# One comparison for both row one-hots, degrees one tile later, key-value sums held in PSUM, an early expert split, and zero products, in a graph, attention and expert layer

## What was changed

It has six parts. (1) In the adjacency loop the two `tensor_scalar` comparisons of a pair become one `tensor_tensor` of 2 x 320 with both inputs broadcast, and the sources are kept as f16. (2) `kvT` stays in PSUM: two products with zeros open the banks, eight rounds accumulate, two small ones close them, and ScalarE and VectorE copy one half each at the end. (3) In the features block the first tile's degree is multiplied after the first features product, each further degree one tile later, with second buffers of `h_b`, `sum_hi`, `sum_lo` and `pdeg`; the bias is loaded first. (4) The first aggregate waits for the last tile's low part later. (5) In `experts` the first four weight chunks are split ahead of the first tile's rows. (6) Products with zeros run on TensorE: 18 before the first turn of x, 10 after it, and 14 at the end of `mix_share_and_route`.

```diff
+def keep_busy(pe, scr, bank, n):
+    for _ in range(n):
+        pe.matmul(bank[:, 0:HALF], scr["zero"][:, 0:P], scr["zero"][:, :].unsqueeze(1).to_broadcast([P, 4, P]), start=True, stop=True)
...
-                if m:
-                    add_kv(m - 1)
...
-            add_kv(C - 1)
+            dve.wait_ge(kv_mm, C)
+            nc.vector.tensor_copy(kvT[:, half(1)], bank[7][:, :])
...
-                pe.wait_ge(kv_added, 2 * m + 2)
+                zero = scr["zero"]
+                if m == 0:
+                    for h in range(2):
+                        pe.matmul(bank[6 + h][:, :], zero[:, :], zero[:, :].unsqueeze(1).to_broadcast([P, 4, P]), start=True, stop=False)
...
             pe.wait_ge(scr["go"], 1)
+            keep_busy(pe, scr, bank[7], 18)
             turn_x(0)
+            keep_busy(pe, scr, bank[7], 10)
...
-        masked = sb("p2_masked", [EC, NCH], F32)
+        masked = sb("p2_masked", [EC, NCH], F16)
...
-                        for j in range(2):
-                            i = nc.vector.tensor_scalar(pick(row, at, j), nodes[:, :], masked2[:, bass.ds(p, 1), j], None, ALU.is_equal)
-                        i.then_inc(hot_ready, 1)
+                        both = [EC, 2, FOLD]
+                        nc.vector.tensor_tensor(row[:, bass.ds(at, 1), :, :].rearrange("p o j i -> p (o j) i"), nodes[:, :].unsqueeze(1).to_broadcast(both),
+                                                masked2[:, bass.ds(p, 1), :].rearrange("p o j -> p (o j)").unsqueeze(2).to_broadcast(both), ALU.is_equal).then_inc(hot_ready, 1)
...
+            sp.dma_start(bias[:, :], io["gb"].to_broadcast([T, D])).then_inc(bias_in, 16)
             load_degree(0)
-            sp.dma_start(bias[:, :], io["gb"].to_broadcast([T, D])).then_inc(bias_in, 16)
             sp.wait_ge(sum_done, 1)
             load_degree(1)
...
+            degree_sum(0, 0)
+            dve.wait_ge(bias_in, 16)
+            with dve.Fori(0, NT // 2 - 1) as i:
                 for b in range(2):
-                    tile(2 * i + b, b)
+                    add_bias(2 * i + b, b)
+                    degree_sum(2 * i + b + 1, 1 - b)
+                    scale(2 * i + b, b)
...
-            degree(0)
             features(1, 1, first=True)
-            degree(1)
-            with pe.Fori(1, NT // 2) as i:
+            degree(0, 0)
+            with pe.Fori(1, NT // 2 - 1) as i:
                 for b in range(2):
                     features(2 * i + b, b)
-                    degree(2 * i + b)
+                    degree(2 * i + (b - 1), 1 - b)
...
             down(first + 3)
+            keep_busy(pe, scr, pgu1, 14)
...
+            split_gu(0, range(C // 2))
             x_high(0)
-            split_gu(0)
+            split_gu(0, range(C // 2, C))
```

More of the change, by code:

```diff
@@ L199, in project_kv @@
         t_mm, t_hi_done, t_lo_done = sem("p1_t_mm"), sem("p1_t_hi_done"), sem("p1_t_lo_done")
-        kv_mm, kv_added = sem("p1_kv_mm"), sem("p1_kv_added")
+        kv_mm = sem("p1_kv_mm")
         edges_in, iotas, edge_step, inside_ready, counted = sem("p1_edges_in"), sem("p1_iotas"), sem("p1_edge_step"), sem("p1_inside_ready"), sem("p1_counted")
@@ L315, in _ @@
                     mirror_high(m + 4)
+            act.wait_ge(kv_mm, C)
+            nc.scalar.copy(kvT[:, half(0)], bank[6][:, :])
         @block.vector
@@ L361, in t_low @@
                     nc.vector.tensor_tensor(t_lo[:, m % 2, half(h)], bank[2 * (m % 2) + h][:, :], t_hi[:, m % 2, half(h)].bitcast(F32), ALU.subtract).then_inc(t_lo_done, 1)
[L363 to L370, removed]
             norm_stats(0, 0)
@@ L520, in products @@
                 pe.wait_ge(k_lo_done, m + 1)
-                pe.wait_ge(kv_added, 2 * m + 2)
+                zero = scr["zero"]
+                if m == 0:
+                    for h in range(2):
+                        pe.matmul(bank[6 + h][:, :], zero[:, :], zero[:, :].unsqueeze(1).to_broadcast([P, 4, P]), start=True, stop=False)
                 for j in range(C):
-                    i = mm3(pe, bank[6 + j // 4][:, tile(j % 4)], t_hi[:, m % 2, tile(j)], t_lo[:, m % 2, tile(j)], k_hi[:, m % 2, tile(j)], k_lo[:, m % 2, tile(j)], True, True)
+                    i = mm3(pe, bank[6 + j // 4][:, tile(j % 4)], t_hi[:, m % 2, tile(j)], t_lo[:, m % 2, tile(j)], k_hi[:, m % 2, tile(j)], k_lo[:, m % 2, tile(j)], False, False)
+                if m == C - 1:
+                    for h in range(2):
+                        i = pe.matmul(bank[6 + h][:, 0:2], zero[:, :], zero[:, 0:2], start=False, stop=True)
                 i.then_inc(kv_mm, 1)
             pe.wait_ge(scr["go"], 1)
+            keep_busy(pe, scr, bank[7], 18)
             turn_x(0)
+            keep_busy(pe, scr, bank[7], 10)
             for t in range(NT):
@@ L1061, in features_and_aggregate @@
         at_hi = sb("p4_at_hi", [T, 2, NT * T], F32R)
-        bias, h_b = sb("p4_bias", [T, D], F32), sb("p4_h_b", [T, D], F32)
+        bias, h_b = sb("p4_bias", [T, D], F32), sb("p4_h_b", [T, 2, D], F32)
         x1 = sb("p4_x1", [T, 2, D], F32)
@@ L1065, in features_and_aggregate @@
         deg_part, deg_low, deg_sum = (sb(f"p4_deg_{n}", [T, T], F32) for n in ("part", "low", "sum"))
-        sum_hi, sum_lo = sb("p4_sum_hi", [T, T], F32R), sb("p4_sum_lo", [T, T], F32R)
+        sum_hi, sum_lo = sb("p4_sum_hi", [T, 2, T], F32R), sb("p4_sum_lo", [T, 2, T], F32R)
         part_done, low_zero = sem("p4_part"), sem("p4_low_zero")
@@ L1071, in features_and_aggregate @@
         ph = scr["ph"] + [ps(f"p4_h{b}", [T, HALF]) for b in range(2, 4)]
-        pdeg = ps("p4_deg", [T, 2])
+        pdeg = [ps(f"p4_deg{b}", [T, 2]) for b in range(2)]
         pagg = [ps(f"p4_agg{h}", [T, HALF]) for h in range(2)]
@@ L1147, in _, with degree_high, tile @@
             carrier = Carrier(nc, scr, act, "scalar")
-            def degree_high(t):
+            def degree_high(t, b):
                 hold(carrier, sum_done, t + 1)
-                nc.scalar.copy(sum_hi[:, :], deg_sum[:, :]).then_inc(sum_hi_done, 1)
+                nc.scalar.copy(sum_hi[:, b, :], deg_sum[:, :]).then_inc(sum_hi_done, 1)
             def root(t):
-                hold(carrier, deg_ready, t + 2)
+                hold(carrier, deg_ready, t + 3)
                 nc.scalar.activation(small[:, 1:2], small[:, 0:1], ACT.Sqrt).then_inc(root_ready, 1)
-            def tile(t):
+            def tile(t, b):
+                hold(carrier, dinv_ready, t + 1)
                 for h in range(2):
-                    hold(carrier, hb_done, 2 * t + h + 5)
                     nc.scalar.activation(hs_hi[:, bass.ds(t, 1), h * HALF:(h + 1) * HALF].rearrange("p o n -> p (o n)"),
-                                         h_b[:, h * HALF:(h + 1) * HALF], ACT.Copy, scale=dinv[:, bass.ds(t, 1)]).then_inc(hi_done, 1)
-            with act.Fori(0, NT) as t:
-                degree_high(t)
+                                         h_b[:, b, h * HALF:(h + 1) * HALF], ACT.Copy, scale=dinv[:, bass.ds(t, 1)]).then_inc(hi_done, 1)
+            degree_high(0, 0)
+            with act.Fori(0, NT // 2 - 1) as i:
+                for b in range(2):
+                    degree_high(2 * i + b + 1, 1 - b)
+                    root(2 * i + b)
+                    tile(2 * i + b, b)
+            degree_high(NT - 1, 1)
+            for t in range(NT - 2, NT):
                 root(t)
-                tile(t)
+                tile(t, t % 2)
             act.wait_ge(h_mm, 2 * NT)
@@ L1173, in _ @@
             nc.vector.memset(ones[:, :].bitcast(F32), 1.0).then_inc(ones_ready, 1)
-            dve.wait_ge(bias_in, 16)
             nc.vector.memset(deg_low[:, :], 0.0).then_inc(low_zero, 1)
@@ L1179, in _, with degree_sum @@
             by_node = lambda x: x[:, :].bitcast(F32).rearrange("p (j i) -> p i j", i=T)
-            def tile(t, b):
+            def degree_sum(t, b):
                 dve.wait_ge(deg_in, 16 * t + 16)
@@ L1190, in tile, with add_bias, scale @@
                 dve.wait_ge(sum_hi_done, t + 1)
-                nc.vector.tensor_tensor(sum_lo[:, :], deg_sum[:, :], sum_hi[:, :].bitcast(F32), ALU.subtract).then_inc(sum_lo_done, 1)
+                nc.vector.tensor_tensor(sum_lo[:, b, :], deg_sum[:, :], sum_hi[:, b, :].bitcast(F32), ALU.subtract).then_inc(sum_lo_done, 1)
+            def add_bias(t, b):
+                for h in range(2):
+                    at = slice(h * HALF, (h + 1) * HALF)
+                    dve.wait_ge(h_mm, 2 * t + h + 1)
+                    nc.vector.tensor_tensor(h_b[:, b, at], ph[2 * b + h][:, :], bias[:, at], ALU.add).then_inc(hb_done, 1)
+            def scale(t, b):
                 dve.wait_ge(deg_mm, t + 1)
-                nc.vector.tensor_copy(small[:, 0:1], pdeg[:, 0:1]).then_inc(deg_ready, 1)
+                nc.vector.tensor_copy(small[:, 0:1], pdeg[b][:, 0:1]).then_inc(deg_ready, 1)
                 dve.wait_ge(root_ready, t + 1)
@@ L1200, in tile @@
                     at = slice(h * HALF, (h + 1) * HALF)
[L1201 to L1204, removed]
```

(49 more changed lines are left out.)

## The program it belongs to

```python
xn = layernorm(x)
# graph part: h = xn W^T + b; self edges added; deg counts the edges of a row
# out[r] = sum over edges (r, c) of deg[r]^-0.5 * deg[c]^-0.5 * h[c]
# mixing part, no softmax: kv = k^T v per head, attn = (q kv) / 8, then W_o
x = x + gnn(xn, edges, W, b) + mix(xn, W_q, W_k, W_v, W_o)
# 8 experts, the best 4 of a row by router softmax, weights renormalised,
# down(silu(gate) * up) of width 512, plus one shared expert of width 256
x = x + ffn(layernorm(x))
```

## The kernel as it stood

| | |
|---|---|
| median of 3 runs | 1698.44 us (1695.91 to 1699.75) |
| profiled execution, its own time | 1700.57 us |
| its span | 1698.8 us |
| mean granted TensorE clock | 0.965 |
| TensorE matmul / weight load busy | 1570.3 us (92%) / 1275.2 us (75%) |
| VectorE / ScalarE / GpSimd busy | 754.0 / 461.2 / 227.1 us |

### One profiled run, no edit

How to read it: one execution, slowest core, us unless ns; L and a number is a source line. 1 busy time by engine, 2 the same in 40 slices (tenths; PEclk the granted TensorE clock), 3 DMA queues, 4 the chain that set the end, 5 groups by cost and what they waited for, 6 DMA issues and landing times. The chain is left out here.

```text
span 1698.8 us, 22618 instructions
## 1 busy us (share of the span) xinstructions
PE 1570.3 (92%) x7374; PEld 1275.2 (75%) x7375; DVE 754.0 (44%) x1631; ACT 461.2 (27%) x888; POOL 227.1 (13%) x440
## 2 busy tenths in 40 slices
PE   6999948887699999999997999999999999999996
PEld 5878826664588787877775888888888888888884
DVE  8456955444466234545556133241424333152421
ACT  3331114222122201133334132231323232141411
POOL 3211100000000000000000112221221212222221
PEclk9999958997899999999998999999999999999998
DMA  7501141333345656222255235262544354252222
GB/s 285 190 25 38 38 173 56 94 107 139 120 156 201 245 188 237 87 103 109 75 199 210 50 86 175 57 203 60 149 113 148 110 146 121 56 191 62 56 56 55
DMA packets 77902, 211.04 MB, mean 124 GB/s; under 512 B 7032, under 2 KB 30328, under 8 KB 77840
## 3 DMA queue, kind: packets, MB, share of 16 engines
q1 hardware_dynamic: 63696, 160.88, 26.7%
q0 software_dynamic: 14144, 49.36, 13.0%
HBM read 152.76 MB, written 59.51 MB: 125 GB/s over the span
## 5 line engine op out<-in xcount | busy, mean ns | idle before, releaser
L2081 DVE TENSOR_TENSOR p_a<-p_sg,p_u 128x512 f32<-128x512 f32 x43 | 29.6, 688 | 342.5 <-PE p_u L117 342.5
L115 PE MATMUL p_y<-p_d_hi,p_aT_lo 128*128 128x512 f32 x364 | 147.3, 405 | 1.9 <-DVE p_aT_lo L2091 1.4
L115 PE MATMUL p_g<-p_gu_hi,p_xT_lo 128*128 128x512 f32 x344 | 140.5, 408 | 5.1 <-DVE p_gu_lo L2065 3.1
L117 PE MATMUL p_y<-p_d_hi,p_aT_hi 128*128 128x512 f32 x364 | 142.7, 392 | 0.0
L116 PE MATMUL p_y<-p_d_lo,p_aT_hi 128*128 128x512 f32 x364 | 142.3, 391 | 0.0
L117 PE MATMUL p_g<-p_gu_hi,p_xT_hi 128*128 128x512 f32 x344 | 135.5, 394 | 0.0
L116 PE MATMUL p_g<-p_gu_lo,p_xT_hi 128*128 128x512 f32 x344 | 135.1, 393 | 0.0
L117 PE MATMUL p_u<-p_gu_hi,p_xT_hi 128*128 128x512 f32 x344 | 134.0, 389 | 0.0
L116 PE MATMUL p_u<-p_gu_lo,p_xT_hi 128*128 128x512 f32 x344 | 133.9, 389 | 0.0
L115 PE MATMUL p_u<-p_gu_hi,p_xT_lo 128*128 128x512 f32 x344 | 133.9, 389 | 0.0
L77 ACT COPY spare<-spare 1x1 f32<-1x1 f32 x126 | 23.8, 189 | 348.2 <-PE p_g L117 164.0
(11 more groups left out here) (380 smaller groups left out, 3452.7 us busy)
## 6 DMA issues: line engine op xcount, KB each, us to landing
gu_raw<-in_gate_up SPq DMA_DIRECT2D x64, 512.0 KB, 6.2
d_raw<-in_down SPq DMA_DIRECT2D x32, 512.0 KB, 6.8
p_x<-in_x SPq DMA_DIRECT2D x20, 512.0 KB, 5.3
xT_hi_ring<-xT_hi SPq DMA_DIRECT2D x20, 512.0 KB, 3.7
xT_lo_ring<-xT_lo SPq DMA_DIRECT2D x20, 512.0 KB, 4.6
AT_hi<-p_hi SPq DMA_DIRECT2D x10, 640.0 KB, 3.3
p_deg_at<-AT_hi SPq DMA_DIRECT2D x10, 640.0 KB, 4.0
p_at_hi<-AT_hi SPq DMA_DIRECT2D x10, 640.0 KB, 4.7
```

The lines of the kernel that those rows point to most:

```text
L115: pe.matmul(out, lhs_lo, rhs_hi, start=start, stop=False)
L117: return pe.matmul(out, lhs_hi, rhs_hi, start=False, stop=stop)
L2081: nc.vector.tensor_tensor(a[:, :], sg[:, :], pu[:, :], ALU.mult).then_inc(a_done, 1)
```

## Measured

Change in run time: -1.1%.

The changed kernel took 1679.37 us (median of 4 runs, 1673.64 to 1683.98) against 1697.99 us before (4 runs). The ratio is 0.9889, with a 95% interval of 0.9855 to 0.9924: 18.6 us faster. The profiled execution is the slowest of the four (1683.98 us); it has a span of 1682.2 us against 1698.8 us, 16.6 us less, at the same mean clock of 0.965.

What follows compares the result with a forecast made beforehand. TensorE was taken to set the end nearly everywhere. Features -10, key-value sums -6.5, experts -3, start zeros -1.5 and comparison -1 us sum to -22 us from 1697.99 us: 1676 us, range 1668 to 1686.

Steps and rivals of the forecast that it cites:

- The features: Features block start: first features product moves into TensorE's 12.2 us hole, some 3 us of waiting return for x; -10 us.
- The key-value sums: Last key-value rounds: without VectorE's additions the 4.3 us wait and the half-clock round nearly vanish; -6.5 us.
- The experts: First gate product of the experts: four chunks split beforehand and a warmer clock; -3 us.
- the zeros close the block later: End of the block before the experts: zero products close it later, eating part of the experts' gain; no size given.
- The start: Start of the kernel: zero products on TensorE there give -1.5 us.
- The comparison: Adjacency pairs: one merged comparison, estimated at 0.86 us, replaces two making 1.0 us a pair; -1 us.
- The fear that it would cost 23 us: Adjacency, 88 pairs: longer comparison adds 0.26 us, still pays whole issue; half other gains lost, 1711 us; slower 0.03.

## Review

### Why the prediction was right on the time, and wrong in some of its parts

The forecast was 1676 us, 1668 to 1686, and the kernel took 1679.37 us, 18.6 us less than before, where 22 us less were forecast. That is in part luck. In the traces the parts for the features, the experts and the comparison gave 8.9 us less than forecast, and the parts for the key-value sums and the start made up 4.3 us of it.

**The main cause.** TensorE lost two long waits, together with the half-clock stretch that came behind one of them. Adding the key-value sums in PSUM instead of on VectorE took away a wait of 4.3 us and let the last 24 products run in 2.7 us instead of 5.4 us. With VectorE's additions put back alone, the kernel took 1685.48 us, and the stretch from the seventh of the eight rounds to the start of the adjacency went from 8.6 back to 16.0 us. Starting the second tile's features ahead of the first degree took away a hole of 11.8 us. With the features block put back alone, the kernel took 1687.98 us, and the stretch from its first features product to the mixing product behind the block went from 219.9 to 225.3 us.

**The features: a term of the sum mis-sized.** I counted 10 us, having taken off 3 us for the load of the next x; the block gave 5.6 us. The next tile's x is loaded only behind the first degree sum. TensorE stood 3.7 us there, about as I had allowed, but I had not priced what follows: the granted clock fell to a mean of 0.81 in the third tile's features, 13.4 us instead of 11.0. So the load cost 6.1 us, not 3. With that load issued ahead of the sum, the hole and the slow tile both went, the stretch fell to 213.9 us and the kernel to 1672.86 us. A smaller part is a hole of 2.3 us that stays ahead of the second tile's features, where the block opens, and that I had not counted; no run takes it away.

**The key-value sums: right, and a little small.** I counted 6.5 us for the wait, the half-clock round and the last additions; that stretch gave 7.4 us. The mechanism was the one I gave, VectorE earlier in every round: in the kernel before, it came to the last round's low part at 215.4 us and to the addition that TensorE waited for at 216.6 us; in the changed kernel it made that low part at 208.6 us. A further 1.7 us in the first blocks of the adjacency also hang on this part, which I had not foreseen. VectorE makes the first block's eight pairs at 0.74 us each in the changed kernel and at 0.90 us with the additions put back, by the same instruction, and starts them 0.5 us later; so it ends them 1.7 us later, and the second block, whose pairs take 0.74 us in both, starts 1.7 us later. Why its pace depends on what ran before is open; no run isolates it.

**The experts: wrong in sign.** I counted 3 us for splitting four weight chunks early and for a warmer clock; the stretch from the first turn of x to the second lost 0.8 us. The step that failed is the early split: it was to be done before the first rows arrive. But the block opens 5.0 us after the last shared down product, 0.8 us after the first tile's rows have landed, so the four splits of 3.9 us stand in front of the rows' own split. With the split put behind the rows again and the zero products kept, the stretch from the first turn to the first up product took 12.8 us instead of 14.4, and the kernel 1674.99 us. I also feared that the zeros close the block later: without them the next one opened just as late (5.0 us), so they do not.

**The start: twice what I counted.** I put 1.5 us on the zero products at the start; the stage from the start of the kernel to the first Gram-times-value product became 3.2 us shorter. The first turn of x, in the kernel before, in the changed kernel, and in the one with VectorE's additions put back (start us, us, instruction):

```profile
10.96 1.94 PE L482 MATMUL p_b<-ident,p_x 128*128 128x128 f32 x8 [10.96 <-DVE p_x L338]
```

```profile
10.75 1.09 PE L482 MATMUL p_b<-ident,p_x 128*128 128x128 f32 x8 [2.73 <-DVE p_x L347]
```

```profile
11.08 1.97 PE L489 MATMUL p_b<-ident,p_x 128*128 128x128 f32 x8 [2.28 <-DVE p_x L345]
```

The first turn takes 1.09 us instead of 1.94 us, and the second turn begins 1.05 us earlier. The first nine products of 512 columns behind the second turn start 0.23 us apart instead of 0.43 us, which shortens the stretch up to the third turn from 5.5 to 4.1 us. The gain isn't steady: in the third kernel the zeros ran too, but the first turn was as slow as before and the stage only 2.0 us shorter. No run takes the zero products away alone, so this term rests on the traces. The Trainium skill ("TensorE: Matmul & The Clock Gate", Part 1) says that "the default state is throttled, and activity releases the throttle"; the traces agree, as in the changed kernel the zero products themselves start 0.43 us apart at first and 0.22 us apart from the tenth on.

**The comparison: the price was right, the gain not.** I estimated 0.86 us for the merged operation; it took 0.82 us. I forecast a gain of 1 us. In the one stretch where it can be read, with 17 of the 88 pairs, it was 0.3 us, and with two comparisons put back the kernel took 1679.08 us, the same. The fear that it would cost 23 us was wrong too: with one instruction less to issue, VectorE makes a pair in 0.74 us instead of 0.85 us, and TensorE, which needs 0.93 us a pair, sets the pace there. The Trainium skill ("Vector Engine (DVE) Microarchitecture Reference", 5.1 Performance modes) says that a two-source operation on 2-byte operands that reads one element 16 times over ran at one result a cycle, without a faster mode. The trace fits that: 640 elements took 821 ns, which is 1.28 ns each, near the 1.34 ns of a two-input operation on 4-byte numbers (685 ns for 512), while a one-input comparison of 320 took 301 ns, 0.94 ns each.

### What to carry to other kernels

When a wait is filled by moving work into it, follow the filled engine to its next input: the load that was hidden by the old wait becomes the new one, and the hole can also cost slower products behind it, here 2.4 us behind a hole of 3.7 us. Before putting work ahead of a tile's arrival on an engine that takes its work in program order, read from the trace whether that engine has any time there; if it opens just as the tile arrives, the work delays the tile. A shorter operation on an engine that doesn't set the pace is worth only what the pacing engine gains, here 0.3 us where it could be read.

### What the runs showed of the hardware

The granted clock differed between runs in the same code at the same place. From the first mixing row to the first features product, all of one code in these three kernels, the stretch took (windows, columns as above: the changed kernel, the one without the end zeros, the one with the early load)

```profile
262.75:416.34 153.59, 132.05 (x542) 91.84 (x543) 83.95 (x142) 36.01 (x50) 0.00 (x0) 0.88 0.31 101
```

```profile
262.74:409.43 146.69, 125.35 (x542) 86.74 (x543) 83.71 (x142) 35.76 (x50) 0.00 (x0) 0.93 0.33 106
```

```profile
262.74:411.48 148.74, 127.78 (x543) 88.68 (x543) 83.80 (x142) 35.93 (x50) 0.00 (x0) 0.91 0.32 105
```

with as many products (the records differ by one) and 6.9 us between the extremes, at a clock of 0.88 and 0.93. The kernel before took 150.9 us there at 0.90. So the 2.7 us that seem lost there in the changed kernel's trace lie within what the same code gives, and single runs can't tell parts of a few us apart.

The clock in the records isn't always the pace. In the kernel before, products of 512 columns started 0.43 us apart at 20 us and 0.23 us apart at 23 us, while the row says 1.00 throughout:

```profile
18.33:23.87 5.54, 5.54 (x20) 4.55 (x19) 5.05 (x10) 1.86 (x4) 2.39 (x1) 1.00 0.62 251
```
